# A graph network on one core: three narrow one-hot operations joined into one wide one in the first edge pass, and a wait ahead of the third gather of each unit in all edge passes

## The diff under test

The wide form of the left operand is used in every step of the first pass. Its four key one-hots are made by one tensor-tensor instruction of 128x512. In all passes, the third gather of every unit but the first of a body is held until all four gathers of the unit in front have landed.

```diff
@@ gather
                             for k in range(K):
+                                if u and k == 2:
+                                    hold(pool, gathered[u - 1], 16 * K * (m + 1))
                                 j = (u * K + k) % CT
                                 nc.gpsimd.indirect_dma_start(
@@ dense_operands
                     v.wait_ge(built, i * PER_BODY + (first + k + 1))
-                    if (first + k) % 2:
-                        nc.vector.scalar_tensor_tensor(
-                            lhs[:, slot], iota_row_b[:].unsqueeze(1).to_broadcast([128, 3, 128]), lo_col[:, bass.ds(tile_at, 1)],
-                            w_parts[:, bass.ds(tile_at, 1), :].rearrange("p o c -> p (o c)").unsqueeze(2).to_broadcast([128, 3, 128]),
-                            ALU.is_equal, ALU.mult)
-                    else:
-                        for part in range(3):
-                            nc.vector.tensor_scalar(lhs[:, slot, part, :], iota_row_b[:], lo_col[:, bass.ds(tile_at, 1)],
-                                                    w_left[:, part, bass.ds(tile_at, 1)], ALU.is_equal, ALU.mult)
+                    nc.vector.scalar_tensor_tensor(
+                        lhs[:, slot], iota_row_b[:].unsqueeze(1).to_broadcast([128, 3, 128]), lo_col[:, bass.ds(tile_at, 1)],
+                        w_parts[:, bass.ds(tile_at, 1), :].rearrange("p o c -> p (o c)").unsqueeze(2).to_broadcast([128, 3, 128]),
+                        ALU.is_equal, ALU.mult)
@@ one_hots
+                if not turned:
+                    nc.vector.tensor_tensor(of(oh, v_), iota_row_b[:].unsqueeze(1).to_broadcast([128, K, 128]),
+                                            p[:, c, j0:j0 + K, c_key].unsqueeze(2).to_broadcast([128, K, 128]),
+                                            ALU.is_equal).then_inc(oh_ready, 1)
+                    return
                 for k in range(K):
                     key_at = p[:, c, j0 + k, c_key:c_key + 1]
-                    if turned:
-                        nc.vector.tensor_scalar(of(ohb, v_)[:, k, :], iota_row_b[:], key_at, None, ALU.is_equal)
+                    nc.vector.tensor_scalar(of(ohb, v_)[:, k, :], iota_row_b[:], key_at, None, ALU.is_equal)
                     ins = nc.vector.tensor_scalar(of(oh, v_)[:, k, :], iota_row_b[:], key_at, None, ALU.is_equal)
                 ins.then_inc(oh_ready, 1)
```

## The program it belongs to

```python
N, E, D = 3125, 50000, 64
# layer 0: one edge pass
e = edge_attr @ We + be
msg = relu(x[src] + e)
aggr = segment_sum(msg, dst, num_segments=N)
# layer 1: ten steps with the same weighted adjacency
def step(h, _):
    agg = segment_sum(h[s] * wn[:, None], d, num_segments=n)
    return ((1.0 - ALPHA) * agg + ALPHA * feat_0, None)
# layer 2: three edge passes
att_in = concatenate([hx[dst], hx[src], edge_attr], axis=-1)
a = sigmoid(relu(att_in @ Wa1[l] + ba1[l]) @ Wa2[l] + ba2[l])
out = segment_sum(a * (xj + ef), dst, num_segments=n) + bias[l]
# layer 3: one edge pass
x_out = segment_sum(silu(bn(concat(x_i, x_j - x_i) @ W.T)), row, num_segments=N)
```

## The kernel as it stood

| | |
|---|---|
| time, median of 3 | 4513.54 us (4512.04 to 4518.23) |
| profiled execution | 4519.06 us, span 4517.1 us |
| PE, DVE, POOL busy, whole span | 3156.7, 2791.2, 3115.6 us |
| first pass (gathers start from 709 us, and end about 1415 us) | in 800 to 1000 us: PE 170.89, DVE 180.92, POOL 161.59 us busy |
| ten steps of layer 1 | about 1415 to 2220 us |
| three passes of layer 2, in 2800 to 3200 us | PE 317.77, DVE 324.17, POOL 291.39 us busy |
| last pass, in 4100 to 4300 us | PE 137.08, DVE 110.04, POOL 151.40 us busy |
| whole span: L806 gathers x2080 | 2111.6 us busy, mean 1015 ns |

### Profiler output for the unedited kernel

One profiled execution on the slowest core, in us unless ns is written; L12 is line 12 of the kernel. 1 busy time (PEld: TensorE's weight loads), 2 busy tenths in 40 slices (PEclk: granted clock), 3 DMA queues, 4 the chain that ended last, 5 costly groups with the idle time before them and its releaser, 6 DMA issues.

```text
span 4517.1 us, 80024 instructions
## 1 busy us (share of the span) xinstructions
PE 3156.7 (70%) x19947; PEld 2112.9 (47%) x19958; DVE 2791.2 (62%) x10030; ACT 936.1 (21%) x3282; POOL 3115.6 (69%) x3058
## 2 busy tenths in 40 slices
PE   1241005888887999999788885888867778566665
PEld 1240002454444343434366664666656666445554
DVE  7972007989898111111488887888878888765554
ACT  0000001434342000000122221322222222111211
POOL 2888776877677888880177774777747777467776
PEclk9999999999998999999899997999978999755555
DMA  4321113333336999999522223222232222211112
GB/s 147 109 37 16 9 9 97 90 86 85 85 89 169 362 364 356 360 358 355 198 63 62 62 63 52 61 62 63 62 53 61 62 63 62 39 30 28 28 28 30
DMA packets 295306, 498.28 MB, mean 110 GB/s; under 512 B 170011, under 2 KB 208540, under 8 KB 293674
## 3 DMA queue, kind: packets, MB, share of 16 engines
q1 hardware_dynamic: 120119, 340.02, 21.2%
q0 software_dynamic: 92160, 115.72, 14.2%
q10 hardware_dynamic: 82800, 40.01, 3.1%
HBM read 435.66 MB, written 58.97 MB: 109 GB/s over the span
## 4 chain that ended last, share of the span: by engine, by line
POOL 41%; PE 26%; issue 17%; DVE 7%; DMA 4%; DVEq 1%; ACT 1%; SPq 1%; POOLq 0%; another core or an unknown queue 0%; ACTq 0%
POOL arena L806 31%; PE ps L1539 25%; POOL rows_dst L791 10%; DMA arena<-table,arena 2%; DMA arena<-rows_dst 1%; DVE arena L1124 1%; PE ps L1724 1%; DMA arena<-in_edge_attr_dram 1%; DVE arena L1126 1%; DVEq L539 1%; DVE arena L1142 1%; DMA arena<-dense 0%; DVE arena L1118 0%; ACT arena L1419 0%; PE ps L1642 0%
## 5 line engine op out<-in xcount | busy, mean ns | idle before, releaser
L806 POOL DMA_INDIRECT arena<-table,arena x2080 | 2111.6, 1015 | 1064.2 <-issue 620.5
L1539 PE MATMUL ps<-arena 128*128 128x96 f32 (+3 forms) x9176 | 1472.9, 337 | 594.7 <-DVE arena L1160 246.9
L1539 PEld LDWEIGHTS ps<-arena 128*128 128x128 f32 (+3 forms) x9176 | 1026.0, 196 | 1010.5 <-issue 631.5
L1539 PE MATMUL ps<-arena,nodes 125*64 125x500 f32 (+2 forms) x3144 | 651.3, 537 | 33.2 <-DMA arena<-dense 22.7
L791 POOL DMA_INDIRECT rows_dst<-stage,arena x400 | 488.6, 1222 | 197.3 <-issue 121.5
L1142 DVE TENSOR_SCALAR arena<-iota_row_b,arena 128x128 f32<-128x128 bf16 x2080 | 588.2, 302 | 0.1
L764 POOL DMA_INDIRECT rows_src<-stage,stage_at x400 | 484.4, 1211 | 117.3 <-issue 110.1
L1154 DVE TENSOR_TENSOR arena<-ps,arena 128x256 f32<-128x256 f32 x416 | 176.6, 424 | 525.0 <-DMA arena<-table,arena 509.8
L1141 DVE TENSOR_SCALAR arena<-iota_row_b,arena 128x128 bf16<-128x128 bf16 x1664 | 455.0, 275 | 2.7 <-PE ps L1539 0.7
L1539 PEld LDWEIGHTS ps<-arena,nodes 125*64 125x64 f32 (+1 forms) x3144 | 244.5, 137 | 350.7 <-issue 318.9
L1243 DVE TENSOR_TENSOR nodes<-nodes,ps 125x256 f32 (+1 forms) x70 | 27.5, 393 | 608.1 <-PE ps L1724 608.1
(11 more groups left out here) (284 smaller groups left out, 3792.8 us busy)
## 6 DMA issues: line engine op xcount, KB each, us to landing
arena<-dense SPq DMA_DIRECT2D x240, 750.0 KB, 7.0
nodes<-dense SPq DMA_DIRECT2D x60, 750.0 KB, 8.0
dense<-arena ACTq DMA_DIRECT2D x150, 250.0 KB
arena<-table,arena POOLq DMA_INDIRECT x2080
arena<-dense SPq DMA_DIRECT2D x60, 500.0 KB, 7.6
arena<-rows_dst SPq DMA_DIRECT2D x208, 96.0 KB
arena<-dense SPq DMA_DIRECT2D x6, 2000.0 KB, 20.8
arena<-pair_rows SPq DMA_DIRECT2D x12, 976.6 KB
```

What stands on the lines that cost most here:

```text
L806: nc.gpsimd.indirect_dma_start(rows[:, u, k, 0:width], None, frm, bass.IndirectOffsetOnAxis(ap=p[:, c, j, c_other:c_other + 1].bitcast(I32 ...
L1539: return nc.tensor.matmul(to, lhsT, rhs, start=start, stop=stop, skip_group_check=True)
```

## Measured

Run time went up by 0.94%.

| | before | after |
|---|---|---|
| time, median | 4512.8 us (4504.85 to 4518.23) | 4556.22 us (4547.9 to 4559.31) |
| ratio, 95% interval | | 1.0094 [1.0083, 1.0105] |
| span of the profiled execution | 4517.1 us | 4558.7 us |
| first gather of the first pass begins | 709.3 us | 706.2 us |
| first copy behind the first pass's sums (a fixed point of the program) | 1431.72 us | 1469.49 us |

The fixed point moved by 37.8 us, though the pass began 3.1 us earlier, so the first pass takes 40.9 us more. All that follows it takes 3.8 us more. The change was lost in the first pass.

A forecast was written before the change was run, and what follows sets the result against it. VectorE, nearly full, would save 0.65 us per unit in the first pass, but GpSimd, slowed to 7.15 us per unit, would become the limit: 0.25 x 104 = 26 us more, 4540 us, between 4458 and 4625 us.

The forecast's parts named there:

- VectorE has 0.65 us less to do per unit, and paces the first pass before: First pass: VectorE, nearly full at 6.9 us per unit, saves 0.65 us per unit, 67 us in 104 units.
- the 0.81 that was scaled from the left operand: First pass: one key one-hot of 512 columns should take 608 x 512/384 = 0.81 us, where four cost 0.89 us.
- GpSimd, second in line, becomes the limit at 7.15 us per unit, 4540 us: First pass: GpSimd, at 6.36 us per unit without idle time but issue, slows to 7.15 us and limits the kernel.
- 26 were forecast: First pass: growth from GpSimd's 7.15 us per unit, 0.25 x 104 = 26 us more.
- 6.9 us per unit: First pass before the change: VectorE's pace, read as 200 us for 29 units.
- Each wide instruction costs the gathers 0.49 us: First pass: gathers' extra 1.35 us per unit, shared among 2.75 wide instructions, is 0.49 us each.
- a bit over half: First pass: share of the added delay charged to GpSimd; charged in full, a unit takes 7.7 us, the kernel 85 us more.
- The 2.03 us that the price was illustrated with: First pass before: length given for the longest gathers, said to begin under the wide instruction that reads two tensors.
- The wide key one-hots add to the delay: First pass: the wide one-hot, also reading two tensors, was counted with the 2.75 added wide instructions as delaying gathers.
- The wait costs 0 to 10 us: All passes: the new wait ahead of the third gather costs 0 to 10 us in all, nothing outside the first pass.
- The row read before: Outside the first pass: previous unit landed 1.26 us after the next unit's first gather began; the third begins at 2.5 us.
- The other side: First pass: wide instruction doesn't delay gathers, GpSimd stays at 6.36 us or quicker; 56 us gained, 4458 us; faster: chance 0.37.

## Afterwards

### Why the forecast of a slower kernel came out, and which of its steps were wrong

The main cause: in the first pass VectorE now runs, in every unit, five or six pairs of a wide left operand (two SBUF tensors, 0.61 us) and a right operand (0.35 us) with nothing between. A GpSimd gather that begins under or just ahead of such a row can be held until it is over. It then ends 0.8 us after the row does and takes up to 5.6 us instead of 0.94. In 720 to 1380 us, 46 of 366 gathers took over 2 us, where 14 of 394 had, and they hold 145 of the 199 us that all took beyond 0.947 us each. The mean gather of 800 to 1000 us went from 1284 to 1490 ns, GpSimd needs 7.14 us per unit of four gathers, and gathers, issue and the gathers' landings are 92% of the chain of waits, where TensorE and VectorE had been. With the wide left operands alone the kernel took 79.5 us more (ratio 1.0179); with narrow ones everywhere no gather took over 1.72 us.

Most gathers that begin there are not held: of the 210 that began between 0.2 us ahead of a row and 1.5 us before its end, 160 took 1.16 us in the mean. What decides between them was not found. The moment at which a gather begins is not enough to tell: of those that began within 0.05 us of a row's start, some took 0.94 us and some the whole row.

What the forecast said, step by step:

- **VectorE has 0.65 us less to do per unit, and paces the first pass before.** The first half is near: 6.24 us per unit became 5.64, 0.60 less, and the wide key one-hots took 0.69 us and not the 0.81 that was scaled from the left operand. The second half left TensorE out, which held 50% of the chain of waits in 800 to 1000 us before. With only the key one-hots made wide, VectorE saved 0.21 us per unit, 22 us in all, the gathers stayed at 1.26 us, and the kernel's time can't be told from no change: 4 us faster, 9 at the lower end of the interval (ratio 0.9991 [0.9981, 1.0001]). So VectorE's gain would not have come through in full even with undisturbed gathers.
- **GpSimd, second in line, becomes the limit at 7.15 us per unit, 4540 us.** 7.14 us, and 4556 us. The sign and the limit were right, and the pass grew by 41 us where 26 were forecast. The error is in where it started from: 6.9 us per unit was read from one stretch of 200 us, cut to whole units, while the 104 units of the pass before went through VectorE at 6.77 us each (727.8 to 1424.6 us). From there to 7.15 it is 0.38 x 104 = 40 us.
- **Each wide instruction costs the gathers 0.49 us, and one gather can't be held by all of them, so a bit over half.** This step was wrong, and it is luck that its sum came out at 7.15. One gather can be held by all of a row: 4.83 us through five pairs. The 2.03 us that the price was illustrated with were also misread: that gather began 0.12 us ahead of the wide instruction, the longest before took 2.80 us, and those that did begin under a wide instruction took 1.40 in the mean. And the delay doesn't go by the number of instructions: with 20 wide ones per body in rows of five instead of 22 that alternate with narrow ones, the mean gather rose from 1.27 to 1.38 us, and 33 gathers took over 3 us where none had.
- **The wide key one-hots add to the delay.** Wrong. Alone they change nothing that can be measured (ratio 0.9991 [0.9981, 1.0001]), and beside wide left operands they take 47 of 79.5 us back. With the four narrow ones, many gathers fell into step: each was let go at a row's end and the next began at the key one-hots ahead of the next row (5.02 us, then 5.81). 66 gathers began there and took 3.0 us in the mean; with the wide key one-hots 28 did, at 1.82. Why the wide one breaks that step wasn't tried.
- **The wait costs 0 to 10 us.** Alone its ratio is 1.0008 [0.9998, 1.0017]. The row read before (landed 1.26 us after the next unit's first gather began) was the usual case but not the only one: near the end of a pass of layer 2 units landed late and the third gather stood 2.0 us. All that comes after the first pass took 3.8 us more. On top of the wide instructions the wait may cost some 10 us: with it the kernel was 43 us slower and without it 33, with intervals of 5 and 8 us. In the first pass of the kernel after, GpSimd waited for a landing ahead of 40 gathers, 16.8 us, where 12 would have been issue anyway.
- **The other side: the wide instruction isn't what delays gathers, 4458 us.** With it gone, the mean gather fell from 1.265 to 1.087 us, so it is, in greater part. Not in whole: 0.14 us over the 0.947 of the other passes remain without it.

The Trainium skill, SBUF — State Buffer, section Who interferes with whom, says that a VectorE instruction with two SBUF inputs contends with a GpSimd instruction that reads SBUF. The same section of the Trainium skill says of VectorE's two-port modes that whichever engine issues first has the shared ports for the whole instruction, and that the other is fully blocked. The trace agrees in so far as a held gather doesn't end until VectorE is through the row. It goes further in one way: such a gather stayed held through ten or more instructions in a row (4.83 us), not one (0.61 us). It is milder in another: 160 of the 210 gathers that began there took 1.16 us in the mean. That the port is what they share was not measured here apart from this pattern. Which instruction of a pair holds the gather, the wide left operand or the right one behind it, was not taken apart either: each row has both, and the kernel with narrow left operands kept the right ones and had no gather over 1.72 us.

### What to carry to other kernels

Before making VectorE instructions fewer and wider, look at what GpSimd issues under them. The price doesn't go by the number of wide instructions. A held gather pays for what is left of the unbroken row, here of pairs of a two-tensor and a wide single-tensor instruction, and whether one is held differs from gather to gather. With narrow ones between none took over 2.8 us, and alternating the forms was worth 80 us here. If GpSimd has no idle time but issue, a gain on VectorE turns into a loss as soon as gathers slow down. And try the parts one by one, and in pairs: here one cost 80 us, one changed nothing alone and gave back 47 beside it, and one could not be told from nothing alone.

### What was not expected of the hardware

A gather of 128 rows, 0.94 us when VectorE is idle, took 4.83 us under five pairs and up to 5.8 us under six, ending 0.8 us after the row's last instruction. Yet most gathers that began under the same rows took 1.16 us. With only narrow left operands none took over 1.72 us. And an undisturbed gather mostly showed the same 0.30 us of idle ahead of it whether one more semaphore wait stood there or not.
